# The output biases of an expert batch: four products in one group that opens the sums, instead of one behind each tile

## The chip, the cores and the metric

The kernel runs on one core of a Trainium2 chip. The metric is the device time of one execution in microseconds; lower is better. Engines are named as in the profile: PE (TensorE), DVE (VectorE), ACT (ScalarE), POOL (GpSimd), SP (SyncE, which issues most transfers).

## What is computed

The reference has two layers. The first mixes a sequence by a gated state recurrence and normalises. The second is a mixture of eight experts over 4096 tokens of 128 values, of which each token takes two:

```
scores = xt @ gate_w
ew, ei = top_k(scores, 2);  ew = softmax(ew)
h = gelu(xt @ w1[e] + b1[e])            # 256 hidden values
o = h @ w2[e] + b2[e]                   # the output bias b2 is what the change is about
y = layernorm(xt + o) * ln_g[e] + ln_b[e]
out = sum over the two chosen e of wE[e] * y ;  x = layernorm(x + out)
```

Everything is float32.

## The kernel before, in words

The first half of the kernel mixes, normalises, picks two experts for each token and, by GpSimd, scatters each token's row twice into buckets in HBM, one bucket for each expert (64 indirect transfers, L1537). A table says for each of 72 tiles of 128 rows which expert it belongs to.

The expert loop then runs over 18 batches of BT = 4 tiles, in two halves of two tiles. Batches 0 to 7 and the last two are written out, eight run in a hardware loop. Each engine has its own loop, and semaphores set the pace:

- SP loads a batch's rows from the buckets (L409) when DVE has used up those of four batches earlier.
- PE, in `expert_batch` (L740), issues for half h: the up products of the next batch (`up`, L709, eight passes of 128 columns in a half, since a float32 product runs as two passes), in the second half the transposes of the batch after that (L706), and then for each of its two tiles `down` (L727): two products of the gelu's output with w2 (L733, four passes) and one of the bias (L735). The bias product has a contraction over three rows only: b2 is split into three bf16 parts, and `ones[0:3]` adds them up on each of the 128 rows. It closes the tile's sum.
- ACT copies the transposed rows (L911) and the experts' w1 (L919), and makes the gelu (L929).
- DVE, in `expert_rows` (L1356), adds the rows to PE's sum (L1369, one half of two tiles at a time, from one bank: bank2 for the first half, bank3 for the second), which releases the bank by `z_ready`, then takes the statistics (L1373, L1377) and writes the normalised rows y (L1381). It waits at the start of a batch until the scatters of four batches earlier have landed (L1361, `yb_stored`). Between batches 0 and 1 it also computes the table of the later batches (`later_table`, up to L1290).
- GpSimd scatters each tile of y to HBM (`scatter_batch`, L1541, issue at L1545), 72 indirect transfers.

Behind the loop DVE makes the experts' weights for each token (L1405), PE transposes them (L767) and opens the eight banks with 16 products of 512 columns (L780, L781), which need nothing of the y rows. When all scatters have landed SP loads y_rows (L420), DVE and ACT weigh them (L1432, L986), PE adds them to the banks (L785, L790), and DVE takes statistics of them (L1441); then ACT writes the output.

Of the kernel before, what the change touches and what calls it, by code (L numbers as in the profile page):

```python
# [13 lines left out]
P = 128  # L14
# [60 lines left out]
def later(k, n):  # L75

    return not isinstance(k, int) or k >= n


def mixer_moe_kernel(nc, x, W_u, b_u, W_g, b_g, A, Bm, Cm, D, gate_w, w1, b1, w2, b2, ln_g, ln_b, out):  # L80
# [3 lines left out]
    FC = HID // P  # L84
# [23 lines left out]
    BT = 4  # L108
# [7 lines left out]
    PARTS = 3  # L116
# [12 lines left out]
    with ExitStack() as ctx:  # L129
        def sb(name, shape, dt=F32):  # L130
            return ctx.enter_context(nc.sbuf_tensor(name, shape, dt))

        def sem(name):
            return ctx.enter_context(nc.semaphore(name))
# [7 lines left out]
        ps_tx, ps_hid, ps_o = [bank[5], bank[4]], [bank[6], bank[7], bank[0], bank[1]], [bank[2], bank[3]]  # L142
# [7 lines left out]
        ones = sb("ones", [P, P], BF16)  # L150
# [18 lines left out]
        w2_sb = sb("w2_sb", [P, E * FC * P])  # L169

        b2_rest = sb("b2_rest", [PARTS, E * P])
        b2_parts = sb("b2_parts", [PARTS, E * P], BF16)
# [50 lines left out]
        hidden = [sb(f"hidden{i}", [P, BT, FC, P]) for i in range(2)]  # L223
# [74 lines left out]
        z_ready = sem("z_ready")  # L298
# [20 lines left out]
        def block_of(s):  # L319

            return slice(s * P, (s + 1) * P)
# [8 lines left out]
        def load_batch_of(engine, regs, table, b):  # L330

            engine.load(regs, table[0:1, bass.ds(b * BT, BT)])

        def values(engine, regs, top):

            return [engine.snap(r, min_val=0, max_val=top) for r in regs]
# [11 lines left out]
        def exists(b):  # L348
            return not isinstance(b, int) or b < BATCHES
# [88 lines left out]
        def _(pe):  # L438
            mm, tr = nc.tensor.matmul, nc.tensor.transpose
# [131 lines left out]
            for k in range(2):  # L571
                ins = tr(ps_state[0][:, block_of(k)], wraw[:, k, :], ident)
# [126 lines left out]
            def transpose_batch(b, q, turn):  # L699
                pe.wait_ge(xb_in[q], 16 * BT * (turn + 1))  # L700
                if later(b, 2):
                    pe.wait_ge(xbT_ready, b - 1)
                elif b == 1:
                    pe.wait_ge(counts_read, 1)
                for s in range(BT):
                    ins = tr(ps_tx[q % 2][:, s * P:(s + 1) * P], xb[q][:, s, 0:P], ident)  # L706
                ins.then_inc(xb_transposed, 1)

            def up(b, q, h):  # L709

                if h == 0:
                    pe.wait_ge(xbT_ready, b + 1)
                    pe.wait_ge(w1_copied, (b + 1) * (BT // 2))
                    if isinstance(b, int) and b == 0:
                        pe.wait_ge(tokens_copied, 2 * GROUPS)
                if later(b, 2):
                    pe.wait_ge(hidden_ready, (b - 2) * BT + 2 * h + 2)
                elif b == 1 and h == 1:
                    pe.wait_ge(counts_read, 2)
                for s in range(2 * h, 2 * h + 2):  # L720
                    for c in range(FC):
                        at = (s % 2) * HID + c * P
                        ins = mm(ps_hid[(q % 2) * 2 + h][:, at:at + P], w1_now[q][:, s, c * P:(c + 1) * P],  # L723
                                 xbT[q % 2][:, s, :], start=True, stop=True)
                ins.then_inc(up_product, 1)

            def down(b, q, s, e):  # L727
                pe.wait_ge(hidden_ready, b * BT + s + 1)
                h, i = s // 2, s % 2
                if i == 0 and later(b, 1):  # L730
                    pe.wait_ge(z_ready, (b - 1) * 2 + h + 1)
                for c in range(FC):
                    mm(ps_o[h][:, i * P:(i + 1) * P], hidden[q % 2][:, s, c, :],  # L733
                             w2_sb[:, bass.ds(e * (FC * P) + c * P, P)], start=(c == 0), stop=False)
                ins = mm(ps_o[h][:, i * P:(i + 1) * P], ones[0:PARTS, :], b2_parts[:, bass.ds(e * P, P)],  # L735
                         start=False, stop=True)
                if i == 1:
                    ins.then_inc(down_product, 1)

            def expert_batch(b, q, turn):  # L740
                if isinstance(b, int) and b == EARLY_BATCHES:
                    pe.wait_ge(table_ready, 2)
                load_batch_of(pe, experts, tile_expert, b)
                e = values(pe, experts, E - 1)
                for h in range(BT // 2):
                    if exists(b + 1):
                        up(b + 1, (q + 1) % NB, h)
                    if h == 1 and exists(b + 2):
                        transpose_batch(b + 2, (q + 2) % NB, turn + (q + 2) // NB)
                    for s in range(2 * h, 2 * h + 2):  # L750
                        down(b, q, s, e[s])
# [9 lines left out]
            count_rows(GROUPS)  # L761
            pe.wait_ge(b2_steps, 2 * PARTS - 1)
            batches(pe, expert_batch)

            pe.wait_ge(wE_ready, 1)
            for h in range(HALF):
                ins = tr(bank[GROUPS - 1][:, block_of(h)], wE[:, 0, h * QUADS * TPG:(h + 1) * QUADS * TPG, :]  # L767
                         .rearrange("p t e -> p (t e)"), ident)
# [9 lines left out]
            for g in range(GROUPS):  # L778
                h, q = g // QUADS, g % QUADS
                mm(bank[g][:].rearrange("p (j d) -> p j d", d=P), ident, pay[0][:, tiles_of(g), 0:P], start=True, stop=False)  # L780
                mm(bank[g][:], wET[:, h, :], lnb_sb[:, tiles_of(q), :].rearrange("k j d -> k (j d)"),  # L781
                   start=False, stop=False)
            for g in range(GROUPS):
                pe.wait_ge(t0_ready, g + 1)
                mm(bank[g][:].rearrange("p (j d) -> p j d", d=P), ident, rows_by_token(g * TPG, TPG, 0),  # L785
                   start=False, stop=False)
                for j in range(TPG):
                    t = g * TPG + j
                    pe.wait_ge(t1_ready, t + 1)
                    ins = mm(bank[g][:, block_of(j)], ident, yin[:, t * TOP + 1, 0:P], start=False, stop=(j == TPG - 1))  # L790
# [4 lines left out]
        def _(act):  # L795
# [14 lines left out]
            def copy_R(n):  # L810
                _, _, dst, width = R_CHAIN[n]
                act.wait_ge(r_product, n + 1)
                f(R[:, dst:dst + width, :].rearrange("p l d -> p (l d)"), ps_r[n][:, 0:width * P], ACT.Copy)\
                    .then_inc(r_ready, 1)
# [765 lines left out]
```

## Time and profile before

| | us |
|---|---|
| median of 3 runs | 272.64 (271.18 to 273.29) |
| the profiled execution: span from its first to its last instruction | 270.1 |
| PE busy | 222.5 (82%) |
| DVE busy | 173.5 (64%) |
| ACT busy | 137.2 (51%) |
| POOL busy | 140.7 (52%) |

The profiled execution has no time of its own beside its span; the median of the runs lies 2.5 us above that span. Busy shares are averages over stages that have different limits. An indirect transfer counts on POOL as busy while its descriptors are made; what lies between two of them shows as idle.

### The profile page before, as it was taken

To read this page: it belongs to the slowest core of one execution; us is meant where nothing else is said; L and a number is where in the kernel's file an instruction comes from. 1 tells how busy PE (TensorE), PEld (TensorE's weight loads), DVE (VectorE), ACT (ScalarE), POOL (GpSimd) and SP (SyncE) were. 2 spreads that over 40 slices of the span, in tenths; PEclk is the share of its full clock that TensorE was granted. 3 is DMA by queue.
4 is the path that set the end of the run, shared out by engine and by line. 5 is a ranking of instruction groups with operands and counts; after the bars stand their busy time and mean duration, and the time that the engine had idled before them with its cause. 6 is when DMAs were issued, how large, how long until landed. Compare 5 with 4: busy or idle time off the path is not lost.

```text
span 270.1 us, 5572 instructions
## 1 busy us (share of the span) xinstructions
PE 222.5 (82%) x1314; PEld 168.6 (62%) x1317; DVE 173.5 (64%) x913; ACT 137.2 (51%) x404; POOL 140.7 (52%) x179
## 2 busy tenths in 40 slices
PE   3999989988799647479999999999999939996530
PEld 2467865766656335467888888888888824454420
DVE  1235538688623989773987666766666780199994
ACT  2243214766341406549766777677767400064863
POOL 8000000677777477777777777777777776000000
PEclk9999999999689975659999999999999977999995
DMA  5990000111111011634434334333341110780224
GB/s 156 296 302 20 0 0 1 32 50 54 59 49 49 32 50 52 154 101 128 101 94 124 92 92 107 109 98 83 99 118 35 51 49 21 289 343 1 78 78 157
DMA packets 22377, 25.66 MB, mean 95 GB/s; under 512 B 4389, under 2 KB 16570, under 8 KB 22349
## 3 DMA queue, kind: packets, MB, share of 16 engines
q1 hardware_dynamic: 17958, 16.84, 21.6%
q0 software_dynamic: 4352, 8.50, 9.4%
q8 instruction: 10, 0.16, 0.3%
q14 instruction: 19, 0.15, 0.2%
q10 hardware_dynamic: 38, 0.01, 0.0%
HBM read 14.15 MB, written 11.71 MB: 96 GB/s over the span
## 4 chain that ended last, share of the span: by engine, by line
PE 52%; DVE 26%; issue 7%; POOL 6%; DMA 4%; ACT 3%; POOLq 1%; DVEq 0%; SPq 0%; ACTq 0%
PE bank L723 11%; PE bank L733 10%; POOL y_rows L1545 6%; PE bank L473 3%; PE bank L735 3%; PE bank L453 3%; PE bank L454 3%; DVE st L1441 2%; PE bank L523 2%; DVE by_token L1432 2%; PE bank L706 2%; PE bank L516 2%; PE bank L467 2%; PE bank L546 2%; PE bank L446 2%
## 5 line engine op out<-in xcount | busy, mean ns | idle before, releaser
L1537 POOL DMA_INDIRECT buckets<-pay,dest x64 | 63.8, 997 | 65.2 <-ACT pay L830 47.3
L1545 POOL DMA_INDIRECT y_rows<-powers_then_yb,row_ids x72 | 71.4, 991 | 22.0 <-issue 17.7
L733 PE MATMUL bank<-w_sb,hidden 128*128 x288 | 47.9, 289 | 0.4 <-DVE z1T L1369 0.4
L929 ACT ACTIVATE hidden<-bank,bcol 128x128 f32<-128x128 f32 x144 | 41.0, 373 | 10.4 <-PE bank L723 8.1
L723 PE MATMUL bank<-xbT,x_tok 128*128 128x128 f32 x288 | 43.1, 296 | 1.5 <-ACT xbT L911 0.9
L733 PEld LDWEIGHTS bank<-w_sb,hidden 128*128 128x128 f32 x288 | 37.7, 191 | 3.1 <-issue 0.6
L723 PEld LDWEIGHTS bank<-xbT,x_tok 128*128 128x128 f32 x288 | 36.4, 199 | 4.2 <-ACT xbT L911 1.3
L919 ACT ACTIVATE x_tok<-w_sb 128x256 f32 x72 | 26.3, 432 | 2.3 <-issue 2.3
L1381 DVE SCALAR_TENSOR_TENSOR powers_then_yb<-z1T,powers_then_yb,gbc 128x128 f32<-128x128 f32 x72 | 22.1, 348 | 5.2 <-DVE powers_then_yb L1377 0.3
L1369 DVE TENSOR_TENSOR z1T<-bank,gates_then_xb 128x256 f32<-128x256 f32 x36 | 15.1, 420 | 11.4 <-PE bank L735 11.1
L830 ACT ACTIVATE pay<-z,nb,tmp 128x128 f32<-128x128 f32 x32 | 13.1, 485 | 16.1 <-DVE nb L1146 16.1
L986 ACT ACTIVATE by_token<-by_token,scale 128x128 f32<-128x128 f32 x32 | 9.8, 387 | 20.4 <-DVE scale L1422 20.4
L911 ACT ACTIVATE xbT<-bank 128x512 f32<-128x512 f32 x18 | 10.8, 600 | 17.3 <-PE bank L706 16.3
L1373 DVE BATCH_NORM_STATS2 stz<-z1T 128x6 f32<-128x128 f32 x72 | 17.5, 285 | 1.2
L473 PE MATMUL bank<-by_token,powers_then_yb 128*128 128x128 f32 x60 | 14.5, 327 | 4.1 <-ACT by_token L819 2.1
L735 PE MATMUL bank<-b_parts,ones 3*128 x72 | 16.2, 225 | 0.0
L473 PEld LDWEIGHTS bank<-by_token,powers_then_yb 128*128 128x128 f32 x60 | 10.5, 212 | 8.3 <-ACT by_token L819 4.3
L467 PE MATMUL bank<-by_token,wT 128*128 128x128 f32 x64 | 13.1, 295 | 1.0 <-DVE by_token L1066 1.0
L1059 DVE COPY by_token<-bank 128x512 f32<-128x512 f32 x8 | 5.5, 691 | 11.8 <-PE bank L446 11.7
L523 PEld LDWEIGHTS bank<-ends,R 128*128 128x128 f32 x64 | 10.0, 226 | 4.8 <-issue 4.4
L785 PE MATMUL bank<-by_token,cat 128*128 128x512 f32 x16 | 8.5, 613 | 5.3 <-ACT by_token L986 5.2
L546 PEld LDWEIGHTS bank<-cat,z1T 128*128 128x128 f32 x64 | 10.0, 226 | 4.5 <-DVE z1T L1132 3.3
(187 smaller groups left out, 400.6 us busy)
## 6 DMA issues: line engine op xcount, KB each, us to landing
gates_then_xb<-buckets SPq DMA_DIRECT2D x72, 64.5 KB
by_token<-y_rows SPq DMA_DIRECT2D x8, 520.0 KB, 6.7
x_tok<-in_L_attn_x_dram SPq DMA_DIRECT2D x8, 256.0 KB, 5.1
out_dram<-out_rows SPq DMA_DIRECT2D x8, 256.0 KB, 2.5
y_rows<-powers_then_yb,row_ids POOLq DMA_INDIRECT x72
w_sb<-in_L_ffn_w_dram SPq DMA_DIRECT2D x1, 1024.0 KB
buckets<-pay,dest POOLq DMA_INDIRECT x64, 2.3
buckets<-pad SPq DMA_DIRECT2D x9, 64.5 KB
```

Source lines behind the costliest of these rows:

```text
L467: ins = mm(ps_state[s % 2][:, 0:P], wT[:, 2, :], u[q][:, block_of(s % TPG)], start=True, stop=(s == 0))
L473: mm(ps_state[s % 2][:, 0:P], pq[:, 0, 1, :], local[h][:, block_of(s - 1)], start=False, stop=True).then_inc(state_product[h], 1)
L523: ins = mm(ps_y[:, block_of(j)].rearrange("p (b c) -> p b c", b=SEQS), R[:, q * TPG + j, :], ends[h][:, :, 0:CH], start=False, stop=(j == ...
L723: ins = mm(ps_hid[(q % 2) * 2 + h][:, at:at + P], w1_now[q][:, s, c * P:(c + 1) * P], xbT[q % 2][:, s, :], start=True, stop=True)
L733: mm(ps_o[h][:, i * P:(i + 1) * P], hidden[q % 2][:, s, c, :], w2_sb[:, bass.ds(e * (FC * P) + c * P, P)], start=(c == 0), stop=False)
L735: ins = mm(ps_o[h][:, i * P:(i + 1) * P], ones[0:PARTS, :], b2_parts[:, bass.ds(e * P, P)], start=False, stop=True)
L919: ins = f(w1_now[q][:, s, :], w1_sb[:, bass.ds(e[s] * HID, HID)], ACT.Copy)
L929: ins = f(hidden[q % 2][:, s, c, :], ps_hid[(q % 2) * 2 + s // 2][:, at:at + P], ACT.Gelu, bias=bcol[:, bass.ds(e[s] * FC + BIAS_ROW + c, 1)])
L1373: ins = v.bn_stats(stz[:, s, :], buf[:, s - 2 * h, :])
L1381: stt(y[:, s, 0:P], buf[:, s - 2 * h, :], y[:, s, P:P + 1], gbc[:, bass.ds(e[s] * P, P)], ALU.subtract, ALU.mult).then_inc(yb_ready, 1)
L1537: pool.indirect_dma_start(buckets, bass.IndirectOffsetOnAxis(ap=dest[:, k, t:t + 1], axis=0), pay[k][:, t, :], None).then_inc(scattered[g ...
L1545: pool.indirect_dma_start(y_rows, bass.IndirectOffsetOnAxis(ap=row_ids[q][:, s:s + 1], axis=0), yb[q][:, s, :], None, bounds_check=TOKENS ...
```

## The change

A new function `biases` issues the four bias products of a batch one after the other, before the first down product of the batch, behind the first half's up products of the next. The first of each bank starts the bank's sums; the down products all add, and the last of each half now signals `down_product`. Before the first bias PE waits until both halves of z of the batch before are made (from batch 1 on). The waits for z in `down` go.

```
--- before.py
+++ after.py
@@ -724,17 +724,20 @@
                                  xbT[q % 2][:, s, :], start=True, stop=True)
                 ins.then_inc(up_product, 1)
 
+            def biases(b, e):
+
+                if later(b, 1):
+                    pe.wait_ge(z_ready, b * 2)
+                for s in range(BT):
+                    mm(ps_o[s // 2][:, block_of(s % 2)], ones[0:PARTS, :], b2_parts[:, bass.ds(e[s] * P, P)],
+                       start=(s % 2 == 0), stop=False, skip_group_check=True)
+
             def down(b, q, s, e):
                 pe.wait_ge(hidden_ready, b * BT + s + 1)
-                h, i = s // 2, s % 2
-                if i == 0 and later(b, 1):
-                    pe.wait_ge(z_ready, (b - 1) * 2 + h + 1)
                 for c in range(FC):
-                    mm(ps_o[h][:, i * P:(i + 1) * P], hidden[q % 2][:, s, c, :],
-                             w2_sb[:, bass.ds(e * (FC * P) + c * P, P)], start=(c == 0), stop=False)
-                ins = mm(ps_o[h][:, i * P:(i + 1) * P], ones[0:PARTS, :], b2_parts[:, bass.ds(e * P, P)],
-                         start=False, stop=True)
-                if i == 1:
+                    ins = mm(ps_o[s // 2][:, block_of(s % 2)], hidden[q % 2][:, s, c, :],
+                             w2_sb[:, bass.ds(e * (FC * P) + c * P, P)], start=False, stop=(c == FC - 1), skip_group_check=True)
+                if s % 2 == 1:
                     ins.then_inc(down_product, 1)
 
             def expert_batch(b, q, turn):
@@ -745,6 +748,8 @@
                 for h in range(BT // 2):
                     if exists(b + 1):
                         up(b + 1, (q + 1) % NB, h)
+                    if h == 0:
+                        biases(b, e)
                     if h == 1 and exists(b + 2):
                         transpose_batch(b + 2, (q + 2) % NB, turn + (q + 2) // NB)
                     for s in range(2 * h, 2 * h + 2):
```

On PE, inside the hardware loop, from the up products of the first half to the first down products of the same half. Before (bank6 is the next batch's up products, bank2 the first half's sums; hidden is gelu's output, ones the bias's constant):

```order
L723 MATMUL bank6<-xbT0,x_tok 128x128 [waits hidden_ready,w1_copied]
L723 MATMUL bank6<-xbT0,x_tok 128x128 x3
L728 REGISTER_ALU
L731 REGISTER_ALU [waits hidden_ready]
L733 ISA [waits z_ready]
L733 MATMUL bank2<-w2_sb,hidden1 128x128
L733 ISA
L733 MATMUL bank2<-w2_sb,hidden1 128x128
L735 ISA
L735 MATMUL bank2<-b2_parts,ones 128x128
L728 REGISTER_ALU
L733 ISA [waits hidden_ready]
```

And in the change:

```order
L723 MATMUL bank6<-xbT0,x_tok 128x128 [waits hidden_ready,w1_copied]
L723 MATMUL bank6<-xbT0,x_tok 128x128 x3
L732 ISA [waits z_ready]
L732 MATMUL bank2<-b2_parts,ones 128x128
L732 ISA
L732 MATMUL bank2<-b2_parts,ones 128x128
L732 ISA
L732 MATMUL bank3<-b2_parts,ones 128x128
L732 ISA
L732 MATMUL bank3<-b2_parts,ones 128x128
L736 REGISTER_ALU
L738 ISA [waits hidden_ready]
```

The bias products stood singly behind each pair of down products; now the four stand together, for both banks, behind one wait for z, and the down products have only the wait for gelu's output.

## Rows read from the trace of the kernel before

**Rows 1.** The page: shares of the chain that ended last, by engine.

```profile
PE 52%; DVE 26%; issue 7%; POOL 6%; DMA 4%; ACT 3%; POOLq 1%; DVEq 0%; SPq 0%; ACTq 0%
```

**Rows 2.** Chain of waits, batch 8 and the next one's start (start us, us, what).

```profile
166.34 1.09 PE bank L723 x8
167.43 0.45 PE bank L733 x4
167.88 0.16 PE bank L735
168.03 0.64 PE bank L733 x4
...
169.92 0.44 PE bank L706 x4
...
171.76 1.09 PE bank L723 x8
```

**Rows 3.** Instructions of line L1545, GpSimd's scatter of y rows.

```profile
L1545 POOL DMA_INDIRECT y_rows<-powers_then_yb,row_ids x72: 982/983/1128, 135.7 to 227.7; - x72
```

**Rows 4.** Timeline of GpSimd, loop start (start us, us, engine, line, operation, tiles, idle before).

```profile
134.46 0.96 POOL L1537 DMA_INDIRECT buckets<-pay,dest  x1 [0.31 <-issue]
135.72 1.13 POOL L1545 DMA_INDIRECT y_rows<-powers_then_yb,row_ids  x1 [0.30 <-issue]
...
141.02 0.98 POOL L1545 DMA_INDIRECT y_rows<-powers_then_yb,row_ids  x1 [0.30 <-issue]
```

**Rows 5.** Timeline of GpSimd, loop end.

```profile
206.99 0.98 POOL L1545 DMA_INDIRECT y_rows<-powers_then_yb,row_ids  x1 [0.31 <-issue]
...
218.59 0.98 POOL L1545 DMA_INDIRECT y_rows<-powers_then_yb,row_ids  x1 [0.30 <-issue]
...
227.74 0.98 POOL L1545 DMA_INDIRECT y_rows<-powers_then_yb,row_ids  x1 [0.30 <-issue]
```

**Rows 6.** Timeline of DVE, second half of batch 1.

```profile
135.90 0.42 DVE L1369 TENSOR_TENSOR z1T<-bank,gates_then_xb 128x256 f32<-128x256 f32 x1
```

**Rows 7.** Timeline of PE, batch 2's first down products.

```profile
134.66 0.71 PE L733 MATMUL bank<-w_sb,hidden 128*128 x4 [0.37 <-DVE z1T L1369]
```

**Rows 8.** Timeline of DVE, batch 16's first y rows, and its last step.

```profile
213.73 0.61 DVE L1381 SCALAR_TENSOR_TENSOR powers_then_yb<-z1T,powers_then_yb,gbc 128x128 f32<-128x128 f32 x2
...
221.80 0.42 DVE L1405 TENSOR_TENSOR wE<-wE 128x256 f32<-128x256 f32 x1
```

**Rows 9.** Chain of waits, the last scatter and its landing.

```profile
227.74 2.12 DMA y_rows<-powers_then_yb,row_ids
```

**Rows 10.** Timeline, all engines: DVE's second-half add and PE's next down products.

```profile
166.38 0.42 DVE L1369 TENSOR_TENSOR z1T<-bank,gates_then_xb 128x256 f32<-128x256 f32 x1 [0.80 <-PE bank L735]
...
167.27 0.61 PE L733 MATMUL bank<-w_sb,hidden 128*128 x4
```

**Rows 11.** Timeline of PE, two bf16 products of 512 columns.

```profile
79.41 0.59 PE L534 MATMUL bank<-table,before 128*128 128x512 bf16 x2
```

**Rows 12.** Windows: busy us of PE, PEld, DVE, ACT, POOL; granted clock; DMA share, GB/s.

```profile
216.20:219.60 3.40, 1.67 (x11) 1.22 (x10) 3.00 (x13) 0.00 (x0) 2.76 (x3) 1.00 0.18 59
219.70:223.00 3.30, 0.69 (x2) 0.29 (x2) 2.28 (x10) 0.00 (x0) 2.52 (x3) 0.50 0.18 59
223.10:226.40 3.30, 2.96 (x4) 1.41 (x5) 0.00 (x0) 0.29 (x1) 2.44 (x3) 0.50 0.08 23
226.50:229.90 3.40, 3.40 (x9) 1.47 (x9) 0.00 (x0) 0.00 (x0) 1.92 (x2) 1.00 0.02 1
```

**Rows 13.** Timeline of PE behind the loop.

```profile
222.28 0.69 PE L767 MATMUL bank<-cat,wE 128*128 128x128 f32 x2 [4.41 <-DVE wE L1405]
223.44 2.07 PE L780 MATMUL bank<-pay,cat 128*128 128x512 f32 x2 [0.47 <-ACT wET L976]
...
238.98 1.13 PE L785 MATMUL bank<-by_token,cat 128*128 128x512 f32 x2
...
241.70 1.05 PE L790 MATMUL bank<-by_token,cat 128*128 128x128 f32 x8
```

**Rows 14.** Timeline of DVE in the tail, first statistics.

```profile
242.62 1.68 DVE L1441 BATCH_NORM_STATS2 st<-bank 128x6 f32<-128x128 f32 x8
```

## The prediction

> **What bounds the kernel now.** I read the shares of the chain first, then the chain through one expert batch, then GpSimd's own rows, because the first two and the third contradict each other. The chain gives PE 52% of the span [rows 1], and inside the expert loop it runs on PE without a break: one batch is 5.42 us (171.76 less 166.34), made of up products, down products and biases [rows 2]. Taken at its word, PE is the bound and each bias counts. But GpSimd carries 72 scatters of y rows, the first at 135.72 and the last at 227.74 us, 71 steps, so 1.296 us from one to the next, and 983 ns of it is the median scatter [rows 3 to 5]. The 0.30 us between two of them is the same where the row says "issue" and where DVE's product had long been there; before 135.72 the payload scatter of 134.46 stands equally close. So GpSimd's engine is never without work between 134 and 228 us: four scatters are 5.18 us a batch. PE at 5.42 us a batch is slower than that, and still never holds it up, because GpSimd starts with a debt. The y rows of the first half of batch 1 are written when DVE's next add starts, at 135.90 and are scattered from 141.02 on, 5.1 us later [rows 4, 6]. The debt melts with PE's 0.2 us a batch: the y rows of batch 16 start at 213.73 and are done, for the first tile, by about 214.1; their scatter (the 65th, seven steps before the last) starts at 218.59 [rows 5, 8]. That is 4.5 us of slack where it is smallest. From the last scatter the end follows by fixed steps: 2.12 us to landing, the loads of y_rows, and the last stage [rows 9].
>
> The loop therefore ends at GpSimd's time, and the chain's PE pieces are slack that the view does not show: it hangs on the wait of GpSimd's queue, which has passed four scatters ahead of the engine.
>
> **What the change removes.** In rows 2, four passes of a down product that follow an up product take 0.45 us (0.1125 each) and four that follow a bias take 0.64; eight up passes after a bias take 1.09 where eight times 0.1125 is 0.90. So a bias costs its own 0.16 and 0.19 at the turn back, 0.35 us, four times a batch: 1.40 of the 5.42. Without biases a batch is 4.02. The four products are all still issued, but in one group: one turn remains (0.35) and three steps inside the group. That step is not in the trace. Below, two bf16 products of 512 columns took 0.59 us together [rows 11], an eighth of which is 0.07 for 128 columns; above, nothing shared at all, 0.35. I take 0.12: the nearest row is the bias's own 0.16 before the turn back, and that still holds some of the turn in. The batch on PE becomes 4.02 + 0.35 + 3 x 0.12 = 4.73 us (bounds 4.58 and 5.42), 0.69 less; over 18 batches 12.4 us of PE time. The Trainium skill, "TensorE: Matmul & The Clock Gate", section "Back-to-back issue gap", gives about 81 ns for load and product pairs of 128 columns; by it the batch would be 4.61. No row here shows such a run with three rows of weights.
>
> In steady state that is faster than GpSimd's 5.18, so PE and DVE run ahead, and the debt grows until DVE must wait for its y buffer, which comes free when the scatters of four batches earlier have landed. GpSimd then has up to three batches queued and cannot notice. Worth of the 12.4 us at the end: nothing.
>
> **What the change adds.** The biases of batch b wait for both halves of z of batch b-1, where the first down product waited for one. Queued behind it on PE: the first half's two down tiles, the second half's up products, the transposes and two more down tiles. Price in the steady state: now DVE's add of the second half starts at 166.38 and ends at 166.80, while PE reaches the next down product at 167.27, after its eight up passes [rows 10]. After the change the last product before them is a down pass, which ends some 0.05 later, and the up passes are 0.19 shorter, but the turn to the first bias (about 0.1 of it before its own start) comes back in: the margin of 0.47 becomes about 0.3. DVE must also be free: it spends some 2.0 us on a half, and PE then leaves it 2.2 us (up 0.90, transpose 0.44, down 0.90). So no wait, barely. Upper bound if DVE is late each time: DVE's two halves, 4.2 us, plus the 0.42 of the add, still under 5.18.
>
> Once it does cost: batch 2. DVE builds the later table between batches 0 and 1 and adds the second half of batch 1 at 135.90 to 136.32 [rows 6]. That moves up by some 0.6 us (batch 0 is shorter), so PE may open batch 2 at about 135.8. Now PE is at that place at 134.29 and waits 0.37 for the first half's z [rows 7]; two shorter batches bring it there at 132.9, so it idles 2.9 us. The last product comes at 135.8 + 3.85 (0.71 of biases, three times 0.90 for down, up and down, and 0.44 for the transposes) + 15 x 4.73 = 210.6, where it ended at 217.87 (222.28 less 4.41 of idle) [rows 13]. Batch 2 itself is some 1.2 us late in its first half; its slack is over 6 us, since the 65th scatter's 4.5 is the smallest. Covered.
>
> DVE's last batch needs the buffer of batch 13, whose last scatter (the 56th, sixteen steps before the last) starts at 206.99 and lands 2.12 later, at 209.1 [rows 5, 9]: no wait, or under 1 us.
>
> **The tail, where the time can move.** After the loop PE waits for DVE's expert weights (221.80 + 0.42 now [rows 8]), transposes them, and fills its wait for the y rows with 32 passes of 512 columns from 223.44 to 238.98, without a gap to the first sum, which is ready just then [rows 13]. Everything up to the last of those passes moves about 7 us earlier: DVE's end at 215, passes from 216.5 to about 232. The y rows do not come earlier. PE then stands idle for some 7 us before 238.98. What idleness does here: PE stopped at 217.87 and the granted clock read 1.00 in 216.20 to 219.60, 0.50 from 219.70 to 226.40, and 1.00 again in the next row, though work had resumed at 222.28 [rows 12, 13]: 4.2 us at 1.2 GHz after it resumed. The same after 238.98 costs half of 4.2, 2.1 us, of PE's time for the first two banks' sums. DVE wants the second bank at about 243.5 (its statistics start at 242.62, 0.2 each, and the fifth reads it); the second bank's sum starts at 241.70 and takes 1.05, so 0.7 is slack [rows 13, 14]. Cost 2.1 - 0.7 = 1.4 us; bounds 0 (the clock comes back at once, or did not fall) and 2.8 (about seven us at half rate, 3.5 less 0.7). I take 1.2, since a shorter stay is as likely as a longer one and costs cannot go under 0. The Trainium skill says in "TensorE: Matmul & The Clock Gate", section "Part 1: The HAM clock gate (the "warmup" mystery)", that idleness throttles the array and activity releases it, which speaks against freeing an engine that nobody waits for. The trace agrees, with a fall in a stretch with 4.41 us of idle [rows 13].
>
> **The sum.** Loop 0, tail +1.2: the profiled span of 270.1 becomes 271.3. The median of the three runs, 272.64, is 2.5 us over that span; with the same distance the time is 273.8 us. A measurement of this kernel tells about 1% (2.7 us) from no change.
>
> **Rivals.**
> - *Hidden, and the tail keeps its clock*: all as above, but the clock holds or is back by 239. For it: the windows [rows 12] show only one such fall. 272.6 us. Chance 0.30, beside 0.45 for the forecast; 0.04 that the biases are no cheaper in a group, with the same 272.6.
> - *The chain is right, PE is the bound*: GpSimd would have to follow PE's pace. 12.4 us less: 260.2. Against it: GpSimd's steady 1.29 us with a debt of 4.5 to 7 us all along. Chance 0.03. Another 0.04 for a partial gain, a tail whose sums find the banks opened earlier and scatters with less beside them, to 268 to 269.
> - *Slower by the new wait*: place, the first bias of each batch; mechanism, DVE's second-half add comes after PE's up products, PE idles each batch and its clock falls. The passes at half clock alone would take twice the 4.02. It decides only when a batch takes more than 5.42 + 4.5/15 = 5.72 us on average, as GpSimd then runs dry. At 6.0 us it is 15 x 0.28 = 4.2 us later: 276.8. Against it the margin of 0.3. Chance 0.06.
> - *Slower by the tail's clock alone*: at its upper bound 2.8 us and above, 275.5 to 276.5. Chance 0.08.
>
> **How the numbers follow.** The likeliest case is the forecast with 273.8; since its neighbour 272.6 holds nearly as much, the two are within 1% of 272.64 together with the case without a cheaper group: 0.79. Faster by over 1%: 0.07. Slower: 0.14. The range of 8 in 10: below, the lowest run shown is 271.18, and the case with no change reaches it; above, the tail's upper bound, 272.64 + 2.8 and a little noise, 276.0.
>
> **What would show it.** Right: 72 scatters from about 135.7 to 227.7, steps of 1.29, none waiting for DVE beyond the 0.30; PE's batch near 4.7 us, the biases as four in a row with one turn; an idle of PE near 133 to 136, its last down product near 211, its 512-column passes over by 233, and the granted clock at 0.5 some time between 235 and 243, with the first statistics of the last stage a microsecond later against the y loads. Wrong: a scatter that starts more than 1.4 us after the one before it within the loop, or a first y scatter at another time; a batch over 5.4 us; the clock at 1.00 through 239 to 243 with a time over 274.

## The result, and the profile after

Over 14 runs of each kernel the change takes 274.01 us (272.86 to 275.99), the kernel before 271.23 us (270.03 to 275.28): ratio 1.0103, interval 1.0081 to 1.0125. The change is slower by 1.0%, some 2.8 us. The kernel before came out 1.4 us under the three runs that stood ahead of the prediction, so the forecast of +1.2 us (273.8) and the measured +2.8 us (274.01) end at nearly the same time by accident of the base. Some executions run in a slower state; every ratio here leaves them out, and the change with light scatters has no ratio because three of its four runs were in it.

The page of the changed kernel: span, PE's busy time, the granted clock in 40 slices, the chain by engine.

```profile
span 271.7 us, 5544 instructions
...
PE 216.2 (80%) x1316; PEld 169.3 (62%) x1317; DVE 173.9 (64%) x913; ACT 136.3 (50%) x404; POOL 140.9 (52%) x179
...
PEclk9999999999599777577959999999999779979795
...
PE 58%; DVE 23%; issue 4%; ACT 4%; DMA 4%; POOL 3%; POOLq 0%; DVEq 0%; SPq 0%; ACTq 0%
```

PE is 6 us less busy (216.2 for 222.5), and the chain names it more, 58% where it was 52 [rows 1]. PEclk is the granted clock, 9 being full speed and 5 half of it. Now the places that the prediction spoke of, in order of time. PE around batch 2 (start us, us, engine, line, operation, idle before):

```profile
135.58 0.74 PE L732 MATMUL bank<-b_parts,ones 3*128 x4 [2.85 <-DVE z1T L1374]
136.26 2.08 PE L738 MATMUL bank<-w_sb,hidden 128*128 x8
```

The pause for z is 2.85 us (2.9 forecast), and what follows runs at half clock: eight down passes in 2.08 us where the next rows have 1.16. One batch of the hardware loop, from one first-half up to the next:

```profile
170.23 1.13 PE L723 MATMUL bank<-xbT,x_tok 128*128 128x128 f32 x8
171.29 0.39 PE L732 MATMUL bank<-b_parts,ones 3*128 x4
171.61 1.16 PE L738 MATMUL bank<-w_sb,hidden 128*128 x8
...
173.94 1.06 PE L738 MATMUL bank<-w_sb,hidden 128*128 x8
174.98 1.13 PE L723 MATMUL bank<-xbT,x_tok 128*128 128x128 f32 x8
```

Four biases take 0.39 together and one takes 0.215 from its start to its end, so the step within the group is just under 0.06 us; from the first of them to the next down product it is 0.32. The batch is 4.75 us here (174.98 less 170.23) against 5.42 before [rows 2]. The batches that are written out take 4.59: their biases start at 143.41, 148.00 and 152.59. GpSimd's scatters, all 72, and two of the timeline:

```profile
L1550 POOL DMA_INDIRECT y_rows<-powers_then_yb,row_ids x72: 982/983/1099, 134.5 to 226.6; - x72
```

```profile
217.63 0.98 POOL L1550 DMA_INDIRECT y_rows<-powers_then_yb,row_ids  x1 [0.31 <-issue]
...
226.64 0.98 POOL L1550 DMA_INDIRECT y_rows<-powers_then_yb,row_ids  x1 [0.30 <-issue]
```

The first at 134.5, the last at 226.6, 92.2 us for 71 steps as before (92.0) [rows 3, 5]: PE's gain bought nothing here. That the whole series lies 1.1 to 1.2 us earlier is not the change's: the first scatter follows the scatters of the tokens' rows into the buckets, which the change does not touch. PE behind the loop:

```profile
216.03 0.69 PE L772 MATMUL bank<-cat,wE 128*128 128x128 f32 x2 [4.88 <-DVE wE L1410]
217.19 2.07 PE L785 MATMUL bank<-pay,cat 128*128 128x512 f32 x2 [0.47 <-ACT wET L981]
...
232.02 1.02 PE L786 MATMUL bank<-lnb_sb,wET 128*128 128x512 f32 x2
237.99 2.08 PE L790 MATMUL bank<-by_token,cat 128*128 128x512 f32 x2 [4.95 <-ACT by_token L991]
...
241.51 1.02 PE L790 MATMUL bank<-by_token,cat 128*128 128x512 f32 x2
...
243.26 1.02 PE L790 MATMUL bank<-by_token,cat 128*128 128x512 f32 x2
...
255.30 2.07 PE L790 MATMUL bank<-by_token,cat 128*128 128x512 f32 x2 [2.77 <-ACT by_token L991]
```

The openings of the banks end at 233.04 (forecast 232), PE pauses 4.95 us (forecast 7), and the first sum takes 2.08 us where the second bank's takes 1.02. Before, PE went from the last opening to the first sum without a pause [rows 13]. DVE's first statistics:

```profile
241.71 0.89 DVE L1446 BATCH_NORM_STATS2 st<-bank 128x6 f32<-128x128 f32 x4
243.46 0.89 DVE L1446 BATCH_NORM_STATS2 st<-bank 128x6 f32<-128x128 f32 x4 [0.86 <-PE bank L795]
```

The second four wait 0.86 us for PE. And then a thing that the prediction did not have: the sums at 255.30 run at half rate too. The sums come in four rounds of two banks each, and DVE and ACT weigh the rows of the next round between them. Windows of the changed kernel (busy us of PE, PEld, DVE, ACT, POOL; granted clock; DMA share, GB/s):

```profile
138.10:141.30 3.20, 3.20 (x17) 3.20 (x16) 1.87 (x8) 0.37 (x1) 2.32 (x3) 0.50 0.27 80
...
238.00:241.50 3.50, 3.50 (x10) 2.47 (x11) 3.29 (x21) 2.54 (x9) 0.00 (x0) 0.51 0.85 334
...
252.60:255.00 2.40, 0.00 (x0) 0.00 (x0) 2.37 (x21) 1.07 (x5) 0.00 (x0) 1.00 0.39 144
255.20:258.40 3.20, 3.10 (x8) 2.07 (x9) 2.58 (x15) 3.20 (x12) 0.00 (x0) 0.50 0.00 0
258.60:261.00 2.40, 2.01 (x13) 1.34 (x11) 1.61 (x12) 0.59 (x2) 0.00 (x0) 1.00 0.58 219
```

The kernel before has the same pause at the same place and kept its clock (its row of PE, and a window):

```profile
255.23 1.12 PE L785 MATMUL bank<-by_token,cat 128*128 128x512 f32 x2 [2.77 <-ACT by_token L986]
```

```profile
255.20:258.40 3.20, 3.17 (x17) 2.21 (x18) 3.13 (x19) 3.20 (x11) 0.00 (x0) 1.00 0.00 0
```

**Where the 2.6 us between the two profiled executions lie.** Measured from DVE's first step behind the y loads (234.93 before, 233.94 after) to the end of the span, the last stage takes 35.2 us before and 37.8 after. Up to ACT's third round of weighing (247.36 before, 247.43 after) the change has lost 1.06, up to the fourth (253.90 and 253.97) still 1.06, and to the end 2.6. So 1.1 us for the fall at 238, 1.5 for the fall at 255; the start of the stage is 1.0 earlier, by the earlier series of scatters, and the spans differ by 1.6.

### The profile page after: what moved, and what is told of

Its sections match the earlier page's. It is cut to its first block, busy times and chain, and to the rows that moved or that the text cites. A ratio compares the mean times of both kernels' runs of the same rounds, so it can differ in the third digit from the quotient of the medians.

```text
span 271.7 us, 5544 instructions
## 1 busy us (share of the span) xinstructions
PE 216.2 (80%) x1316; PEld 169.3 (62%) x1317; DVE 173.9 (64%) x913; ACT 136.3 (50%) x404; POOL 140.9 (52%) x179
## 4 chain that ended last, share of the span: by engine, by line
PE 58%; DVE 23%; issue 4%; ACT 4%; DMA 4%; POOL 3%; POOLq 0%; DVEq 0%; SPq 0%; ACTq 0%
PE bank L738 12%; PE bank L723 12%; PE bank L473 3%; POOL y_rows L1550 3%; PE bank L706 3%; PE bank L453 3%; PE bank L454 2%; PE bank L546 2%; PE bank L467 2%; PE bank L732 2%; PE bank L516 2%; PE bank L790 2%; PE bank L523 2%; PE bank L795 2%; DMA by_token<-y_rows 2%
## 5 line engine op out<-in xcount | busy, mean ns | idle before, releaser
L1550 POOL DMA_INDIRECT y_rows<-powers_then_yb,row_ids x72 | 71.5, 993 | 21.9 <-issue 16.8
L723 PE MATMUL bank<-xbT,x_tok 128*128 128x128 f32 x288 | 42.3, 295 | 1.5 <-ACT xbT L916 0.9
L738 PE MATMUL bank<-w_sb,hidden 128*128 x288 | 42.4, 294 | 0.0
L723 PEld LDWEIGHTS bank<-xbT,x_tok 128*128 128x128 f32 x288 | 38.2, 207 | 3.2 <-ACT xbT L916 1.3
L790 PE MATMUL bank<-by_token,cat 128*128 128x512 f32 x16 | 10.4, 737 | 9.6 <-ACT by_token L991 9.6
L546 PEld LDWEIGHTS bank<-cat,z1T 128*128 128x128 f32 x64 | 10.8, 242 | 4.5 <-DVE z1T L1137 3.3
L546 PE MATMUL bank<-cat,z1T 128*128 128x136 f32 x64 | 12.1, 347 | 1.6 <-DVE z1T L1137 1.6
L795 PEld LDWEIGHTS bank<-by_token,cat 128*128 128x128 f32 x64 | 10.1, 225 | 4.9 <-issue 3.4
```

What stands on the lines that cost most here:

```text
L546: ins = mm(ps_tok[j // 2][:, c:c + CW], z1T[g % 2][:, block_of(j)], cat[:], start=True, stop=True)
L738: ins = mm(ps_o[s // 2][:, block_of(s % 2)], hidden[q % 2][:, s, c, :], w2_sb[:, bass.ds(e * (FC * P) + c * P, P)], start=False, stop=(c = ...
L1550: pool.indirect_dma_start(y_rows, bass.IndirectOffsetOnAxis(ap=row_ids[q][:, s:s + 1], axis=0), yb[q][:, s, :], None, bounds_check=TOKENS ...
```

## The experiments

In the table "tail" is that stretch, from DVE's first step behind the y loads to the end, in the profiled execution; it leaves out where the scatters happened to begin. Each tail is that of a single execution, which can lie at either end of its kernel's runs, so the ratios decide and the tails show where the time lies. With light scatters the y loads come earlier, so that their tails are longer and compare only with each other.

| kernel | ratio to before (interval) | openings end | tail, us |
|---|---|---|---|
| before | 1 | 238.9 | 35.2 |
| the change | 1.0103 (1.0081 to 1.0125) | 233.0 | 37.8 |
| tail filled | 0.9999 (0.9972 to 1.0027) | 237.2 | 35.2 |
| tail and rounds filled | 0.9996 (0.9973 to 1.0018) | 238.5 | 35.1 |
| rounds alone filled | 1.0014 (0.9995 to 1.0032) | 233.0 | 36.4 |
| two groups | 1.0106 (1.0078 to 1.0135) | 232.7 | 37.9 |
| before, short openings | 1.0112 (1.0079 to 1.0144) | 233.2 | 38.6 |
| before, rounds filled | 0.9999 (0.9973 to 1.0025) | 239.1 | 36.1 |
| wait alone | 1.0166 (1.0127 to 1.0204) | 243.4 | 39.3 |
| wait alone, short openings | 1.004 (1.0005 to 1.0075) | 235.7 | 35.2 |
| before, light scatter | 1.0015 (0.9974 to 1.0056) | 238.5 | 40.6 |
| the change, light scatter | (median 265.81 us) | 232.3 | 41.3 |
| the change, light scatter, rounds filled | 0.9745 (0.97 to 0.979) | 233.8 | 41.0 |

**1. Give PE something to do in the tail.** On top of the change, before the last bank is opened:

```
+                if g == GROUPS - 1:
+                    for _ in range(23):
+                        mm(bank[g][:], before[:], table16[:], start=True, stop=True)
```

> The change, plus 23 bf16 products of 512 columns on PE (0.216 us each, 5.0 us in all) before the last bank is opened, so that PE is busy until about 238 us instead of stopping at 233.0. If PE's half clock after its pause is what the change costs, the granted clock reads 1.00 from 238 to 242, the first bank's sums take 0.86 + 0.86 us again instead of 1.87 + 1.65, and most of the 2.8 us comes back: ratio to before 1.000 to 1.006 (the second pause near 253 is not touched and may still cost up to 1.6 us). If the tail's clock does not matter (the y loads or DVE set the end), the ratio stays at 1.010.

271.53 us, ratio 0.9999: all of the loss is gone, by 5 us of work that nobody needs. Its windows:

```profile
233.30:237.20 3.90, 3.90 (x15) 1.54 (x12) 3.45 (x22) 1.28 (x5) 0.00 (x0) 1.00 1.02 419
237.30:241.30 4.00, 4.00 (x22) 2.81 (x23) 3.79 (x24) 3.04 (x11) 0.00 (x0) 1.00 0.76 302
247.30:250.50 3.20, 3.20 (x11) 2.20 (x10) 3.17 (x24) 3.20 (x11) 0.00 (x0) 0.50 0.05 17
```

PE is busy through the wait for the y rows and the clock stays at 1.00 over the first sums. In this execution the clock fell later, in the third round, and that cost nothing: the tail is 35.2. The slow sums of the third round only shortened the pause behind them, from 2.77 us to 1.12, and the fourth round ran at full clock. So a fall is not a loss by itself; where DVE waits for the sums behind it, it is.

**2. Fill the pauses between the rounds too.**

```
+                for _ in range({4: 6, 6: 10}.get(g, 0)):
+                    mm(bank[g][:], before[:], table16[:], start=False, stop=False)
                 pe.wait_ge(t0_ready, g + 1)
```

> As the kernel with the filled tail, plus zero products added to the sums (0.216 us each): 6 before the fifth bank's sums and 10 before the seventh's, in the two pauses of PE between rounds (1.8 and 2.8 us). If the fall of the clock at 255 us in the changed kernel's trace is part of the loss, the clock stays at 1.00 to the last sum and the ratio to before is 0.994 to 1.000. If that fall was chance or costs nothing, the same time as with the tail alone filled.

271.61 us, ratio 0.9996, no clock below 1.00 between the openings and the last sum, and no gain over the first experiment. Once the tail is filled, what falls between the rounds cost on average is below what these intervals can tell (some 0.3%).

**3. The rounds alone.** The second edit without the first:

> The change with the zero products in the two pauses between rounds only; PE's long pause before the first sum stays. If both falls of the clock share the loss, the first stays (clock 0.5 near 238, about 1.1 us) and the second goes: ratio 1.003 to 1.007, between the change (1.010) and the change with the tail filled (1.000). If the first fall is all of it, 1.009; if the second is, 1.000.

271.78 us, ratio 1.0014 (0.9995 to 1.0032). A loss shared by both falls was expected at 1.003 or more; this is nearer to the last of the expected cases, the second fall as all of it (1.000). Yet experiment 1 filled only the place of the first and brought all back as well. The windows of the profiled execution:

```profile
233.10:235.30 2.20, 0.00 (x0) 0.00 (x0) 0.94 (x6) 0.00 (x0) 0.00 (x0) 1.00 1.03 422
235.50:242.10 6.60, 3.86 (x11) 2.83 (x12) 6.06 (x37) 4.24 (x15) 0.00 (x0) 0.50 0.90 363
242.30:247.00 4.70, 4.70 (x28) 3.36 (x27) 3.65 (x30) 0.46 (x2) 0.00 (x0) 1.00 0.01 2
252.60:256.00 3.40, 2.79 (x15) 1.33 (x15) 3.37 (x28) 2.08 (x8) 0.00 (x0) 1.00 0.41 154
```

Here the fall before the first sum is in place (0.50 from 235.5 to 242.1) and costs 1.3 us of the tail (36.4); the one at 255 is gone. In the profiled executions the two falls are thus worth 1.1 to 1.3 and 1.5 us. Over the runs, by the ratios, filling the rounds alone brings back 2.4 us and the tail alone all 2.8, each more than its own part in the profiled executions. A possible reason, not tested by itself, is that the two are not independent: what the clock does early moves the later pauses, as the 1.12 us of experiment 1 show. How they share the 2.8 us over the runs stays open.

**4. The same pause without the change.** The kernel before without `mm(bank[g][:], wET[:, h, :], lnb_sb[...])`, eight of the sixteen opening products:

> The kernel before without the 8 products that open the banks with the layer norm's bias (left out of the result). This takes 6.9 us of PE work away, all of it in PE's wait for the y rows: PE then stops near 232 as in the changed kernel. If the pause and the clock are the cause, less work is slower: clock 0.5 after the pause and the ratio 1.004 to 1.010. If not, 0.997 to 1.000.

274.35 us, ratio 1.0112. Eight products fewer make the kernel 1% slower, as much as the change does and a little more than expected. In the profiled execution, the slowest of the six (276.05), the first and second bank's sums, the first behind a pause of 6.45 us:

```profile
239.70 2.07 PE L783 MATMUL bank<-by_token,cat 128*128 128x512 f32 x2 [6.45 <-ACT by_token L984]
...
243.27 1.75 PE L783 MATMUL bank<-by_token,cat 128*128 128x512 f32 x2
```

2.07 and 1.75 us instead of 1.02. Neither the grouping nor the new wait is in this kernel, so the pause and the clock are enough for the loss.

**5. Grouping without the new wait.** Two biases before each half's down products, each pair with its own half's wait:

```
-            def biases(b, e):
+            def biases(b, e, h):
...
-                    pe.wait_ge(z_ready, b * 2)
-                for s in range(BT):
+                    pe.wait_ge(z_ready, (b - 1) * 2 + h + 1)
+                for s in range(2 * h, 2 * h + 2):
```

> The change with the biases in two groups of two, each before its half's down products and waiting for its own half's z, as before the change. If the loss is the tail's clock, the loss stays, though the new wait is gone: PE's batch about 4.9 us, PE ends near 210, pauses for 5 to 7 us before the first sum, clock 0.5 there, ratio 1.005 to 1.013. If the new wait costs, ratio 1.000.

274.27 us, ratio 1.0106: the loss without the wait. Both falls are there, behind pauses of 5.69 and 2.78 us:

```profile
238.36 2.08 PE L789 MATMUL bank<-by_token,cat 128*128 128x512 f32 x2 [5.69 <-ACT by_token L990]
...
255.74 2.07 PE L789 MATMUL bank<-by_token,cat 128*128 128x512 f32 x2 [2.78 <-ACT by_token L990]
```

**6. The new wait without the grouping.** In the kernel before:

```
-                if i == 0 and later(b, 1):
-                    pe.wait_ge(z_ready, (b - 1) * 2 + h + 1)
+                if s == 0 and later(b, 1):
+                    pe.wait_ge(z_ready, b * 2)
```

> The kernel before with the change's wait alone: the first down product of a batch waits for both halves of z of the batch before; the biases stay where they were. If the loss is the tail's clock, no change: PE's batch stays at 5.42 us, batch 2 starts 1.7 us late, PE ends at about 219.5, the smallest slack of a scatter falls to about 2.5 us, ratio 0.997 to 1.004. If the new wait is what costs, 1.010 like the change.

276.09 us, ratio 1.0166: my expectation failed. The scatters are not what it hurts: the smallest slack between a finished y row and its scatter in this trace is still 0.9 us, and the last scatter starts at 227.0. What it hurts is the other path to the same point:

```profile
218.23 0.71 PE L733 MATMUL bank<-w_sb,hidden 128*128 x4 [0.74 <-DVE z1T L1369]
...
225.43 0.69 PE L767 MATMUL bank<-cat,wE 128*128 128x128 f32 x2 [3.94 <-DVE wE L1405]
226.59 2.08 PE L780 MATMUL bank<-pay,cat 128*128 128x512 f32 x2 [0.47 <-ACT wET L976]
...
242.38 1.02 PE L781 MATMUL bank<-lnb_sb,wET 128*128 128x512 f32 x2
243.24 1.02 PE L785 MATMUL bank<-by_token,cat 128*128 128x512 f32 x2
```

PE ends the loop 3.6 us later (221.5 against 217.9), and 4.2 us later counted from its first product of the loop, which came 0.6 earlier here. Of that 1.9 are the longer pause at batch 2 (2.28 for 0.37), some 1.5 the half clock behind it, and 0.7 a pause at the last batch. The openings, at half clock for longer, take 16.8 us for 15.5 and end at 243.4, and the first sum starts 4.9 us after ACT has the rows ready. In the kernel before, openings and y rows arrive together at 238.9 [rows 13]. I had read the missing gap as "filled" and not as "no slack".

**7. The wait alone, with short openings.** The sixth kernel without the eight products of the fourth:

> The kernel before with the wait alone, and without the 8 products that open the banks with the layer norm's bias (left out of the result; 6.9 us of PE work in the tail). The wait alone cost 4.5 us, and its trace shows PE's opening products ending at 243.2, 4 to 5 us after the y rows are there. If that path (DVE's last add, expert weights, PE's openings) set the end, it now ends near 236.5, PE pauses only about 2 us, and the time is that of the kernel before, ratio 0.996 to 1.004: 4 to 5 us less than the wait alone. If the wait delays the scatters instead, the ratio stays near 1.016.

271.47 us, ratio 1.004 (1.0005 to 1.0075), by the ratios 3.4 us less than the sixth. So most of the wait's cost went through PE's openings and not through the scatters. The twelve runs are of two kinds, seven from 270.8 to 271.5 and five from 273.5 to 275.4; the profiled one, with its tail of 35.2, is of the lower kind, and what sets the other apart was not traced.

Beside experiment 4 this is the plainest sign of the clock: the same short openings, with a wait added, are 2 us faster (1.004 for 1.0112). PE comes later, so that it pauses 2.61 us before the first sum and not 6.45, and the sum runs at full clock:

```profile
238.27 1.13 PE L783 MATMUL bank<-by_token,cat 128*128 128x512 f32 x2 [2.61 <-ACT by_token L984]
```

**8. GpSimd out of the way.** Three of four scatters a batch, in the kernel before and in the change (`for s in range(BT - 1)` in `scatter_batch`, the counts of `yb_stored` to match, y_rows filled early with a constant):

> The kernel before with 3 of 4 scatters a batch (the fourth tile's rows are left out; y_rows is filled with a constant early in the run). GpSimd then needs 3.9 us a batch, less than PE's 5.42, so PE sets the loop. If GpSimd's queue is the bound of the kernel before, the time falls by 5 to 7 us, to GpSimd following DVE's last rows at 220.8. If PE is the bound, no gain.

> The changed kernel with the same 3 of 4 scatters a batch. With GpSimd out of the way the change should show its worth on PE: DVE's last rows at 214.3 instead of 220.8, so 5 to 7 us less than the kernel before with light scatters (0.975 to 0.982 of it). If the grouped biases gain nothing on PE, or the wait takes it back, the two are equal.

The kernel before: 272.43 us, ratio 1.0015, no gain, against my expectation of 5 to 7 us. The last scatter starts at 221.7 there, 6 us earlier, and DVE has y rows at

```profile
230.99 0.17 DVE L1423 TENSOR_SCALAR tmpz<-by_token 128x16 f32<-128x16 f32 x1 [9.01 <-DMA by_token<-y_rows]
```

but PE comes to the first sum at

```profile
238.30 1.02 PE L791 MATMUL bank<-by_token,cat 128*128 128x512 f32 x2
```

0.7 us before where it stood with all scatters (238.98). Taking the one path away leaves the other, nearly as long. The clock has a part in this result too: in this execution it fell behind the last pause between rounds,

```profile
253.82 2.07 PE L791 MATMUL bank<-by_token,cat 128*128 128x512 f32 x2 [2.77 <-ACT by_token L992]
```

and DVE's last statistics waited 1.4 and 1.6 us for the slow sums. Three of the ten runs are at 269.6 to 269.9, some 1.5 us under the median of the kernel before; even those are far from the 5 to 7 us that were expected.

The change with light scatters: 261.05 us in one run, 265.78 to 266.65 in three others. The lowest is 8.5 us under the lowest of the kernel before with light scatters (269.56), the others 5.8 to 6.7 us under its median; experiment 9 gives a ratio for it.

**9. The light change with filled rounds**, to see whether the two values are the clock between the rounds:

> The changed kernel with 3 of 4 scatters a batch (the fourth tile's rows are left out; y_rows filled with a constant early), plus 6 and 10 zero products in PE's two pauses between rounds. With the clock held over those pauses the time should stay at the lower of the two values that the light changed kernel showed (261.1 and 265.8): about 261 to 263 us, 9 to 11 us below the kernel before with light scatters (272.4). If the two values have another cause, they remain.

264.93 us, 261.75 to 265.78, ratio 0.9745 (0.97 to 0.979), against 1.0015 for the kernel before with light scatters: with GpSimd out of the way the grouped biases are worth some 7 us, at the upper end of what was expected in experiment 8 (5 to 7). The expected 261 to 263 us failed: the spread remains though no sum of the last stage ran at half clock in the profiled execution, so it has another cause. Both profiled executions took 265.78 us, at the upper end, and the cause stays open.

**10. The kernel before with filled rounds.**

> The kernel before plus 6 and 10 zero products in PE's two pauses between rounds of the last stage. If the clock's fall at 255 us needs the changed kernel's shape or is a matter of where the pause happens to lie, it also strikes the kernel before in some runs, and this gains 0 to 1 us: ratio 0.996 to 1.000. If the zero products come late for the sums behind them, 1.002 to 1.005.

270.93 us, ratio 0.9999. Nothing to gain there on average.

No kernel here that computes the whole result beats the kernel before. The two paths to 238.9 would both have to become shorter; a way to shorten GpSimd's (y scatters without the bounds check) was not tried, because the padding rows of different batches would then write the same rows of HBM unordered.

## Why the prediction was right, and where it was not

The mechanism was right: no gain from the faster loop, and a loss from the clock behind PE's longer pause. That 274.01 lies beside the forecast of 273.8 is in part luck. Against its base the change lost 2.8 us and not 1.2, which by size is the rival "slower by the tail's clock alone", with its chance of 0.08.

- **GpSimd's scatters hide the loop's gain**: right. 12.4 us of PE time were forecast, batches went from 5.42 to 4.75, 92.2 us of scatters stayed. Experiments 8 and 9 show that the gain exists once GpSimd's path is free too.
- **"The loop ends at GpSimd's time, and the chain's PE pieces are slack"**: half wrong. Two paths reached the first sum together, GpSimd's scatters with the y loads, and PE's last product with DVE's weights and PE's openings. Experiments 6 and 8 show it: a later PE costs at once, a lighter GpSimd gains nothing that the ratio shows (1.0015). PE had slack towards the scatters and none towards its own openings. For the rival "slower by the new wait" the price was therefore wrong: it does not decide at a batch of 5.72 us, but as soon as PE's end is late (1.0166 with 3.6 us). In the change the grouping pays for the wait, and that is why the error did not show.
- **In-group step**: 0.12 assumed, just under 0.06 measured, below the lower bound of 0.07. In the hardware loop 0.15 us appear in its place before the up products of the next batch (eight passes need 0.89 us, and from the down products at 173.94 to the up at 174.98 it is 1.04), so the batch came out at 4.75, as summed; where the batches are written out it is 4.59. What the 0.15 us are is not shown.
- **Wait at the first bias**: no pause in the steady state, 2.85 us at batch 2: right. Two things were not in the sum for PE's last product: the half clock behind that pause (batch 2 takes 7.83 us from its biases to the next, where 4.59 is the rule: 3.2 us) and a pause of 0.91 us for z at the last batch. The last product still ended at 211.2, near the forecast 210.6, by luck: the sum gave the last two batches the full 4.73 us each, though they have no transposes and the last has no up products (2.7 us too much), and the written-out batches are shorter than it had them.
- **The tail's clock, +1.2 us**: mechanism right, shown by experiments 1 and 4; its first fall measured 1.06. The term was mis-sized because it had one fall: I let the last stage run on at full clock although rows 12 end at 230, and did not look at PE's later pauses. The second fall cost 1.5 in the profiled execution; the two together are 2.6 there, and over the runs the change loses 2.8.

The Trainium skill, "TensorE: Matmul & The Clock Gate", section "HAM oscillation — how this bites in real kernels", describes the same: after PE's wait the array is throttled again and the next work starts cold, so a pause is paid a second time by the work behind it. Experiment 4 agrees, with a loss of 3 us for eight products less.

## What to carry to other kernels

A gap of zero between two pieces in a timeline can mean that two paths end together; shorten one of them in an experiment before calling either the bound. An engine made faster in front of a fixed arrival only moves its pause, and if the engine is PE, the work behind the pause can run at half clock: look at what follows every pause that grows, to the end of the kernel, and fill the one whose successor is waited for.

## What the runs showed of the hardware

- Bias products with three rows of weights, bf16, 128 columns: just under 0.06 us apart when four stand together; alone between float32 products each cost 0.35 us, worked out from rows 2. Most of the cost lay in the turns.
- A pause of 2.77 us between rounds left the clock at 2.4 GHz in the kernel before and was followed by 1.2 GHz in the change. Experiment 7 kept full clock behind 2.61 us and lost it behind 2.44 us in its third round. The length of a pause does not decide by itself.
- 5 us of useless bf16 products on PE bought back 2.8 us of execution (ratio 1.0103 to 0.9999).
- At half clock a pair of passes of the tail takes 2.08 us where it takes 1.02 at full clock, yet that costs time only where another engine waits for it: the third round of experiment 1 ran at half clock and the tail stayed at 35.2 us.
